# Edge sort of a four-layer graph network: ranks moved from the counting pass into the pass that makes the positions

**Trace summary.** The page is one execution under the profiler, slowest core; times in us unless marked ns, Lnnn a source line. Parts: engine busy times, 40 slices in busy tenths (PEclk is TensorE's granted clock), DMA queues, the critical chain, the costliest instruction groups (busy, mean ns, idle before and its releaser), DMA issues.

```text
span 6341.2 us, 81977 instructions
## 1 busy us (share of the span) xinstructions
PE 4729.9 (75%) x22785; PEld 3301.5 (52%) x22785; DVE 4611.1 (73%) x5602; ACT 2162.9 (34%) x3980; POOL 3439.1 (54%) x3112
## 2 busy tenths in 40 slices
PE   7624999996999633577774767777778999964548
PEld 4313888885888533233333656666656555451213
DVE  9893776446999699899996888888875000159796
ACT  5622434443655134455552222222205000133223
POOL 0077877777777777899994777777730000000000
PEclk6657999998999855899996888788888999967777
DMA  9995444447999899622255666666641444136574
GB/s 228 248 236 109 139 140 139 140 136 236 309 307 311 262 336 332 207 80 71 71 143 169 217 211 219 217 214 219 218 91 52 150 153 153 36 85 217 176 230 127
DMA packets 695979, 1161.89 MB, mean 183 GB/s; under 512 B 268057, under 2 KB 483588, under 8 KB 681701
## 3 DMA queue, kind: packets, MB, share of 16 engines
q1 hardware_dynamic: 329371, 539.69, 30.4%
q0 software_dynamic: 134656, 328.87, 17.0%
q10 hardware_dynamic: 231626, 289.16, 13.1%
HBM read 672.47 MB, written 484.93 MB: 183 GB/s over the span
## 4 chain that ended last, share of the span: by engine, by line
DVE 31%; PE 30%; POOL 18%; issue 12%; DMA 7%; SPq 1%; ACT 1%; DVEq 0%; ACTq 0%; POOLq 0%
POOL slots_by_block_pair L967 13%; PE psall L1556 10%; PE psall L1707 8%; DVE arena L2291 6%; DVE arena L2301 6%; DVE arena L2262 6%; DMA arena<-table_x,arena 5%; POOL arena L1000 4%; PE psall L1640 4%; DVE arena L2355 3%; DVE arena L2518 3%; DVE arena L1931 1%; POOL idle L969 1%; PE psall L1671 1%; PE psall L1479 1%
## 5 line engine op out<-in xcount | busy, mean ns | idle before, releaser
L989 POOL DMA_INDIRECT slots_by_src<-arena,pos_s x806 | 1391.4, 1726 | 254.3 <-issue 235.3
L1000 POOL DMA_INDIRECT arena<-table_x,arena x856 | 953.7, 1114 | 365.5 <-issue 244.4
L967 POOL DMA_INDIRECT slots_by_block_pair<-arena x806 | 833.4, 1034 | 557.4 <-DVE arena L2042 290.5
L1617 PE MATMUL psall<-arena 128*65 128x313 f32 (+1 forms) x2800 | 868.0, 453 | 262.0 <-DVE arena L2301 262.0
L1640 PE MATMUL psall<-arena 128*125 128x256 f32 x1712 | 582.1, 513 | 354.2 <-DVE arena L2355 354.2
L1159 ACT ACTIVATE arena<-psall 128x500 f32<-128x500 f32 (+3 forms) x668 | 306.6, 466 | 1379.4 <-PE psall L1652 1055.2
L1523 PE MATMUL psall<-shared_w,arena 128*128 128x256 f32 x3264 | 751.2, 383 | 1.6 <-DVE arena L2194 1.6
L1617 PEld LDWEIGHTS psall<-arena 128*65 128x65 f32 (+1 forms) x2800 | 337.4, 130 | 791.6 <-DVE arena L2301 404.8
L1640 PEld LDWEIGHTS psall<-arena 128*125 128x125 f32 x1712 | 441.7, 265 | 471.4 <-DVE arena L2355 374.1
L1556 PE MATMUL psall<-arena 128*128 128x250 f32 x2880 | 625.3, 376 | 68.6 <-DVE arena L2241 42.0
L1523 PEld LDWEIGHTS psall<-shared_w,arena 128*128 128x128 f32 x3264 | 606.3, 191 | 76.3 <-DVE arena L2194 1.7
(11 more groups left out here) (331 smaller groups left out, 6959.0 us busy)
## 6 DMA issues: line engine op xcount, KB each, us to landing
arena<-slots_by_src SPq DMA_DIRECT2D x107, 1040.0 KB
filters<-arena ACTq DMA_DIRECT2D x204, 520.0 KB, 2.7
arena<-filters POOLq DMA_DIRECT2D x202, 520.0 KB, 6.0
slots_by_src<-shared_on SPq DMA_DIRECT2D x8, 9230.0 KB, 86.2
weights_out<-arena ACTq DMA_DIRECT2D x125, 320.0 KB, 3.0
arena<-counts SPq DMA_DIRECT2D x50, 781.5 KB, 4.4
counts<-arena ACTq DMA_DIRECT2D x125, 312.5 KB
weights_in<-arena ACTq DMA_DIRECT2D x125, 312.5 KB
```

The lines of the kernel that those rows point to most:

```text
L967: G.indirect_dma_start(slots_c, bass.IndirectOffsetOnAxis(ap=pos_c[:, j, q:q + 1], axis=0), rec_c[:, c, :], None).then_inc(s["scattered_c" ...
L989: G.indirect_dma_start(slots_s, bass.IndirectOffsetOnAxis(ap=pos_s[:, c:c + 1], axis=0), ring_s[:, g % SLOTS, c % TG, :], None).then_inc(r ...
L1000: G.indirect_dma_start(hg[:, f % 2, j, :], None, t_x1, bass.IndirectOffsetOnAxis(ap=pay_s[:, f % 2, j, S_IDX:S_IDX + 1].bitcast(I32), axis ...
L1617: last = MM(ps[gat_bank(n, wn, h_, c)][0:F + 1, 0:z - a], rows, g["e1"][:, q % g["RE"], a:z], start=(b == 0), stop=(b == NT - 1))
```

**Starting point.**

- time, median of 3 runs (lowest, highest): 6336.28 us (6331.66, 6352.36)
- span of the profiled execution, on the profile's own clock: 6341.2 us
- busy in the span: PE 4729.9, PEld 3301.5, DVE 4611.1, ACT 2162.9, POOL 3439.1 us
- mean granted TensorE clock: 0.842 of full speed
- chain that ended last, largest lines: POOL L967 (scatter of the records) 13%, PE L1556 (count pass) 10%
- blank fill of the second slot list: 12 DMAs, about 9230 KB each, 86 us from issue to landing
- DMA engines' mean busy share, 114 to 277 us / 320 to 560 / 560 to 900: 1.03 / 0.98 / 0.40

**Computes.**

```python
# L0: attention, 4 heads
e = leaky_relu(a_src[src] + a_dst[dst], 0.2)
ex = exp(e - segment_max(e, dst)[dst])
out = segment_sum(h[src] * (ex / segment_sum(ex, dst)[dst]), dst) + bias
...
# L1: filters from the edge attributes
filt = silu(rbf @ Wf1 + bf1) @ Wf2 + bf2
agg = segment_sum(x[col] * filt, row)
...
# L2: weighted sums both ways
a_in  = segment_sum(feat_in[src] * iw, dst)
a_out = segment_sum(feat_out[dst] * ow, src)
...
# L3: two more attention layers like L0, with one head
```

**Patch.**

- The first pass now only counts: it turns the source one-hots alone, and makes the counts of each column. TensorE counts the source blocks of each lane from the turned one-hots (`lane_counts`); VectorE's block counts are gone.
- Ranks come in a joint pass with the positions: per group, destination one-hots are built once more and turned, shared buckets found, ranks reduced, start places multiplied and picked with the same destination one-hots. Start places have three PSUM banks instead of eight.
- GpSimd copies the four columns of the records.
- The later set of small weights is loaded ahead of the blank fill, which is cut into 24 pieces: 14 where it was, ten between the attribute loads of the filters' steps.
- The pair list and its tables are loaded without a wait for the filters' stores; the count pass on TensorE waits for the filters itself.

```diff
 F_STEPS, W_STEPS, AHEAD = NG // F_G, T1 // CT_G, 3
+FILLS, FILLS_EARLY = 24, 14
 
 GATE_TILES = 4
 GW = GATE_TILES * P
...
 
-            for n in range(12):
-                a, b = T * n // 12, T * (n + 1) // 12 + n // 11
+            for to, frm in W_MORE:
+                sp.dma_start(to, frm).then_inc(s["w_more"], 16)
+
+            def blank(n):
+                a, b = T * n // FILLS, T * (n + 1) // FILLS + n // (FILLS - 1)
                 sp.dma_start(vs[:, a:b, :], fill_s.unsqueeze(1).to_broadcast([LANES, b - a, S_REC]))\
                   .then_inc(s["blank_s"], 16)
 
+            for n in range(FILLS_EARLY):
+                blank(n)
             sp.wait_ge(s["ends_out"], 1)
             sp.dma_start(d_ends, bends[0:NT, :]).then_inc(s["ends_in"], 16)
             sp.wait_ge(s["r_end"], 1)
             for a, b in lanes_of(P):
                 sp.dma_start(xs0[a:b], by_node(x)[a:b]).then_inc(s["in_x"], 16)
-            for to, frm in W_MORE:
-                sp.dma_start(to, frm).then_inc(s["w_more"], 16)
 
             av = edge_attr_20[0:(LANES - 1) * EC, :].rearrange("(p e) c -> p e c", e=EC)
             a_last = edge_attr_20[(LANES - 1) * EC:E, :].unsqueeze(0)
@@ -757,6 +763,8 @@
             sp.dma_start(ends_b, d_ends.rearrange("s d -> (s d)").partition_broadcast(LANES)).then_inc(s["ends_in"], 16)
             for it in range(2, FILTERS):
                 attr_load(it)
+                if it % 2 == 0 and FILLS_EARLY + it // 2 - 1 < FILLS:
+                    blank(FILLS_EARLY + it // 2 - 1)
...
               .then_inc(s["tab_out"], 16)
@@ -767,9 +775,6 @@
                     sp.wait_ge(fst[sl], 16 * (EP // GE_C))
 
 
-            filters_done()
-            for to, frm in W_LATE:
-                sp.dma_start(to, frm).then_inc(s["w_next"], 16)
             sp.wait_ge(s["tab_out"], 32)
             sp.dma_start(tables, d_tab).then_inc(s["tab_in"], 16)
             sp.wait_ge(s["as_out"], 16)
@@ -777,6 +782,9 @@
             for n in range(12):
                 cut = slice(n * (T1 // 12), (n + 1) * (T1 // 12))
                 sp.dma_start(pay_c[:, cut, :], vc[:, cut, :]).then_inc(s["cb_pay"], 16)
+            filters_done()
+            for to, frm in W_LATE:
+                sp.dma_start(to, frm).then_inc(s["w_next"], 16)
 
             sp.dma_start(by_block[:, HEADS - 1, :, 0:P], scores_of(HEADS - 1)).then_inc(s["as_in"], 16)
 
...
 
+            pool.wait_ge(s["split"], 1)
+            G.tensor_copy(rec_c[:, :, C_S], s_lo[:, 0:EC])
+            G.tensor_copy(rec_c[:, :, C_D], d_lo[:, 0:EC])
+            pool.wait_ge(s["in_ew"], 16 * 6)
+            G.tensor_copy(rec_c[:, :, C_OW], ew2[:, 0:EC])
+            settle(G.tensor_copy(rec_c[:, :, C_W], ew[:, 0:EC]))
+            pool.sem_inc(s["split"], 1)
             pool.wait_ge(s["blank_c"], 16 * 12)
-            pool.wait_ge(s["q_rec"], 1)
             for b in range(Q_BATCH):
                 pool.wait_ge(s["q_pos"], b + 1)
                 for j in range(Q_CUT[b], Q_CUT[b + 1]):
...
+            pool.wait_ge(s["blank_s"], 16 * FILLS)
             def own_load(g):
                 pool.wait_ge(fst[g % SLOTS], 16 * (g // SLOTS + 1))
                 if g >= SLOTS:
...
 
-            def turn_copies(g):
-                act.wait_ge(s["r_turn"], 2 * g + 1)
-                A(flat(sqt[:, 4 * g:4 * g + 4, :]), ps[0], ACT.Copy).then_inc(s["r_tcp"], 1)
-                act.wait_ge(s["r_turn"], 2 * g + 2)
+            for g in range(QG):
+                act.wait_ge(s["r_turn"], g + 1)
+                A(flat(sqt[:, 4 * g:4 * g + 4, :]), ps[g % 2], ACT.Copy).then_inc(s["r_tcp"], 1)
+                act.wait_ge(s["r_cnt"], g + 1)
+                A(flat(bt[:, 1 + 4 * g:5 + 4 * g, :]), ps[2 + g % 2][:, 0:4 * NT], ACT.Copy).then_inc(s["r_tcp"], 1)
+
+            def turned_copy(g):
+                act.wait_ge(s["r_turn"], QG + g + 1)
                 if g >= 3:
                     act.wait_ge(s["r_same"], 4 * (g - 2))
                 A(flat(dqt[:, g % 3, :, :]), ps[1], ACT.Copy).then_inc(s["r_tcp"], 1)
-                act.wait_ge(s["r_cnt"], g + 1)
-                A(flat(bt[:, 1 + 4 * g:5 + 4 * g, :]), ps[2 + g % 2][:, 0:4 * NT], ACT.Copy).then_inc(s["r_tcp"], 1)
 
             def shared(g):
...
 
-            for g in range(NQ // 4 + 1):
-                if g < NQ // 4:
-                    turn_copies(g)
-                if g:
-                    shared(g - 1)
-
-            for n in range(NQ // QP):
+            def spread_parts(n):
                 act.wait_ge(s["q_part"], n + 1)
                 if n >= 2:
                     act.wait_ge(s["q_mm"], QP // 2 * (n - 1))
@@ -1042,6 +1052,16 @@
                     quarter = slice(32 * q, 32 * (q + 1))
                     A(spread[quarter, n % 2, :, q, :], parts[quarter, n % 2, :, :, :].rearrange("p j k d -> p j (k d)"),
                       ACT.Copy).then_inc(s["q_sp"], 1)
+
+            turned_copy(0)
+            for g in range(QG):
+                if g + 1 < QG:
+                    turned_copy(g + 1)
+                if g == 0:
+                    spread_parts(0)
+                shared(g)
+                if g % 3 == 0 and g // 3 + 1 < NQ // QP:
+                    spread_parts(g // 3 + 1)
 
             def normalised(it, sl, to, rows=None):
...
 
-            pe.wait_ge(s["consts"], 3)
-
-            def turn_onehots(g):
+            pe.wait_ge(s["consts"], 2)
+
+            def turned_onehots(to, g, a):
+                for j in range(4):
+                    last = MM(to[:, LANES * j:LANES * (j + 1)],
+                              sd[:, g % 3, a, j, :, :].rearrange("p q k -> p (q k)"), idnh[:, :],
+                              start=True, stop=True)
+                return last
+
+            def turn_sources(g):
                 pe.wait_ge(s["r_built"], 2 * g + 2)
-                for a in range(2):
-                    if g:
-                        pe.wait_ge(s["r_tcp"], 3 * (g - 1) + a + 1)
-                    for j in range(4):
-                        last = MM(ps[a][:, LANES * j:LANES * (j + 1)],
-                                  sd[:, g % 3, a, j, :, :].rearrange("p q k -> p (q k)"), idnh[:, :],
-                                  start=True, stop=True)
-                    last.then_inc(s["r_turn"], 1)
+                if g >= 2:
+                    pe.wait_ge(s["r_tcp"], 2 * (g - 2) + 1)
+                turned_onehots(ps[g % 2], g, 0).then_inc(s["r_turn"], 1)
 
             def column_counts(g):
                 if g >= 2:
-                    pe.wait_ge(s["r_tcp"], 3 * (g - 2) + 3)
+                    pe.wait_ge(s["r_tcp"], 2 * (g - 2) + 2)
                 for j in range(4):
                     for q in range(4):
                         last = MM(ps[2 + g % 2][32 * q:32 * (q + 1), NT * j:NT * (j + 1)], sd[:, g % 3, 0, j, q, :],
                                   sd[:, g % 3, 1, j, q, 0:NT], start=True, stop=True, tile_position=(0, 32 * q))
                 last.then_inc(s["r_cnt"], 1)
 
+            def lane_counts(g):
+                pe.wait_ge(s["r_tcp"], 2 * g + 1)
+                for j in range(4 * g, 4 * g + 4):
+                    last = MM(ps[4][:, 0:NT], sqt[:, j, :], fold[:, 0:NT], start=(j == 0), stop=(j == NQ - 1))
+                if g == QG - 1:
+                    last.then_inc(s["r_cnt"], 1)
+
+            for g in range(QG + 1):
+                if g < QG:
+                    turn_sources(g)
+                    column_counts(g)
+                if g:
+                    lane_counts(g - 1)
+
+            def turn_destinations(g):
+                pe.wait_ge(s["r_built"], 2 * QG + g + 1)
+                if g:
+                    pe.wait_ge(s["r_tcp"], 2 * QG + g)
+                turned_onehots(ps[1], g, 1).then_inc(s["r_turn"], 1)
+
             def shared_buckets(g):
 
-                pe.wait_ge(s["r_tcp"], 3 * g + 2)
+                pe.wait_ge(s["r_tcp"], 2 * QG + g + 1)
                 for pair in ((0, 1), (2, 3)):
                     for q in pair:
                         if g:
...
 
-            for g in range(NQ // 4 + 1):
-                if g == NT + 1:
-
-                    pe.wait_ge(s["cnt_ready"], 1)
-                    MM(ps[2][:, 256:256 + NT], utri[:, :], cnt[:, :], start=True, stop=True)
-                    MM(ps[2][:, 320:320 + NT], ones[:, :], cnt[:, :], start=True, stop=True)\
-                        .then_inc(s["prefix_ready"], 1)
-                if g < NQ // 4:
-                    turn_onehots(g)
-                    column_counts(g)
-                if g:
-                    shared_buckets(g - 1)
-
-            pe.wait_ge(s["r_dve"], 1)
-            pe.wait_ge(s["r_tcp"], 3 * (NQ // 4))
-            MM(ps[0][:, 0:NT], sel_all, tot_f, start=True, stop=True)
-            MM(ps[0][:, 32:32 + NT], sel_low, tot_f, start=True, stop=True).then_inc(s["r_pe"], 1)
-            pe.wait_ge(s["r_dve"], 2)
-            MM(ps[1][:, 0:1], sel_blk, ends[:, NT - 1:NT], start=True, stop=True).then_inc(s["r_pe"], 1)
-
```

(176 more changed lines are left out.)

**After the run.** The kernel now needs 2.2% less time.

| | before | after |
|---|---|---|
| time, median (lowest, highest), 4 runs each | 6342.08 us (6331.66, 6352.36) | 6200.66 us (6194.38, 6203.64) |
| ratio to before, 95% interval | | 0.978 (0.9763, 0.9797) |
| profiled execution: time, span | span 6341.2 us | 6199.59 us, span 6197.5 us |
| busy, VectorE / TensorE / GpSimd | 4611.1 / 4729.9 / 3439.1 us | 4570.0 / 4764.3 / 3413.6 us |
| chain that ended last, largest line | scatter of the records, 13% | filters' last matmul line L1562, 11% |

A forecast was written before the change was run, and what follows sets the result against it. Scatters and filters both end at the count pass; with the scatters moved off the path, the filters bind. Counting 117 us earlier, with 7 us taken for late fills, gave 6336 - 110 = 6226 us, range 6170 to 6290.

The forecast's parts named there:

- Before, the scatters decided: Ahead of the count pass at 1500.0 us: scatters' last landing at 1471.5 and filters' end at 1446.5; the scatters move first.
- The scatters' start: GpSimd's 806 scatters: start near 145 us instead of 302.5, at 1.45 us each end near 1320, off the path.
- The end of the positions: VectorE ends positions near 437 us instead of 467.8, about 30 us saved after the joint pass's own stalls.
- stalls of the joint pass: PE, ACT and VectorE hand groups round: 6 us a group estimated; at 9, with late fills holding attribute loads, 6370 us.
- The waits for ranks: 16.0 us of waits beside the rank reduces; most of them were to be saved before positions end.
- x behind the fill: x statistics waited until 545.2 us behind all fills; with 14 of 24 ahead, 35 us allowed, they start near 472.
- The filters' start: TensorE's filters start 73 us earlier, following the x statistics, and end near 1373 us.
- The late fills: Ten late fills among the filters compete with their loads and stores, costing 7 us.
- The gap behind the filters: Between filters and count pass, 53 us shrink to some 10, tables and pairs already loaded; counting begins near 1383.
- Behind the count pass: Everything after the count pass moves along with it: 6336 - 110 = 6226 us.

**Why the prediction came out right, and which of its terms were off.**

The main cause, by the runs: two queues of work ended close together ahead of the count pass, GpSimd's 806 scatters (last at 1471.5 us before) and TensorE's filters (last at 1446.5), and the change moved both, by about 150 and 97 us. The count pass started at 1366.0 instead of 1500.0 us, 134 of the 141 us gained. Neither alone would have done. Early filters alone brought nothing: with the changed kernel's scatters held to their old start the ratio was 1.0000, and with the fill's split alone in the old kernel 1.0004. Early scatters alone (with the new order of the loads kept) brought a third: with the whole fill ahead of x again, so that the filters started at 598.9 us and not at 494.0 (592.9 before), the ratio was 0.9921, about 50 us.

- **Before, the scatters decided.** The prediction put both queues on the path and dealt with the scatters first; the trace before shows that they ended last. In its chain, the pair load, the copies of the pairs' weights into PSUM and the one-hots follow the last scatter, and the count pass starts 53 us behind the last filter (start, us, what):

```profile
1480.89 10.08 DMA arena<-slots_by_block_pair
1491.63 2.81 DVE psall L2226 x3
1494.47 1.72 DVE arena L2235
...
1500.01 2.03 PE psall L1556 x4
```

  The prediction's 1471.5 us for the last landing is the start of that transfer; it took 2.1 us more.
- **The scatters' start.** Predicted near 145 us and an end near 1320 (145 and 1169 us make 1314); measured 131.7 and 1321.8. That the end came out within 2 us is partly luck: the start was 13 us too late, and the 806 scatters took 1190 us and not 1169, 7.6 us of it a wait for the second batch of positions. The ranks' 126.7 us with 16.0 us of waits, and the block counts, did leave the stretch ahead of the scatters. That the scatters would be off the path afterwards was right, but by little: with the scatters held, the count pass came 29 us behind the last one, so that 1321.8 would have let it start near 1351, only 15 us ahead of the 1366.0 that it had.
- **The end of the positions.** Predicted 437 instead of 467.8 us, 30 us saved; measured 424.1, 43.7 us saved. This term was undersized by 13 us. The prediction set the work saved off against stalls of the joint pass (ranks and positions in one), and they hardly came: VectorE was busy for 285.7 of its 304 us, and the ranks came at 5.7 us a group where 6 was the estimate. The waits for ranks, most of which were to go, shrank only from 16.0 to 12.8 us. With the block counts put back on VectorE the positions ended at 461.7, 37.6 us later, so that most of the 43.7 us are the counts that TensorE now makes.
- **x behind the fill.** Right in its mechanism, though x was not the load that VectorE waited for longest. From the end of the positions to the x statistics the old kernel took 77.4 us, the new one 21.0 (predicted 35); with the whole fill ahead of x it was 124.9 us, and the ratio went from 0.978 to 0.9921. VectorE's longest wait for a load in this stretch (us in total, times, longest), in the kernel before, after, and after with the whole fill ahead of x:

```profile
DVE arena L2075 <- DMA arena<-in_L_gnn_ad_g: 58.6, 1, 58.6
```

```profile
DVE arena L2132 <- DMA arena<-in_edge_attr: 2.9, 1, 2.9
```

```profile
DVE arena L2132 <- DMA arena<-in_edge_attr: 107.0, 1, 107.0
```

  Before, it was for the later set of small weights (`W_MORE`), issued behind x, and SyncE issued x only at 507.2 us, behind the fill; after, it is for the first tile of edge attributes, also issued behind x. The change moved those weights ahead of the fill as well. With the fill's split alone in the old kernel, and the weights still behind x, the stretch took 30.3 us, so the split made most of the gain and the weights' place some 9 us. The Trainium skill, page "DMA: Bandwidth & Descriptors", section "Queues, rings and completion order", says that each DMA engine takes the descriptors of a ring in their order. No run here shows this order by itself: with the whole fill ahead, SyncE issued x only at 522.7 us, 41 us behind the last piece (481.9), so that the late issue and the order cannot be told apart.
- **The filters' start** is the sum of the two: 98.9 us earlier (43.7 + 56.4, less 1.2 between the statistics and the first filter), where 73 were predicted. It is the largest miss in the sum, 26 us: 13 at the positions and 14 at the loads behind the fill, less that 1.2.
- **The late fills.** The prediction took 7 us for the ten pieces among the filters; the filters took 855.1 us against 853.6, so 1.5. That is no more than traces differ: 852.4 us with no piece among the filters, 853.4 to 856.6 in the other runs of the changed kernel's variants. The windows' view of 390 us from about the first filter on, before and after (stretch and its length, busy us (instructions) of PE, PEld, DVE, ACT and POOL, PEclk, DMA share, GB/s), shows a DMA share twice as high and TensorE still busy nearly throughout:

```profile
592.00:982.00 390.00, 390.00 (x2043) 323.83 (x2042) 282.46 (x464) 155.58 (x372) 306.64 (x315) 0.99 0.44 138
```

```profile
490.00:880.00 390.00, 387.58 (x2037) 321.61 (x2038) 283.77 (x464) 156.71 (x374) 304.61 (x313) 1.00 0.93 259
```

- **The gap behind the filters.** Predicted to shrink from 53 to 10 us; measured 16.9. The chain of the kernel after, from the last filters on (start, us, what), holds a store of the filters, which VectorE waits for before it reuses their place, and then the copies of the pairs' weights (L2256) and the first one-hots (L2265 to L2271), for all of which 10 us are too few:

```profile
1342.61 6.92 PE psall L1562 x32
...
1350.43 6.33 DMA filters<-arena
...
1357.65 2.82 DVE psall L2256 x3
1360.49 1.72 DVE arena L2265
1362.21 1.67 DVE arena L2267
1363.88 1.64 DVE arena L2271
1365.51 0.52 issue
1366.03 15.17 PE psall L1595 x60
```

  With the old order of the loads the gap was 37 us and the time 19.2 us more; the other part of the shrinkage, about 16 us, is put down to the scatters, which no longer end last; no run shows it by itself.
- **Behind the count pass** everything was taken to move along, and the count pass's start accounts for 134.0 of 141.4 us. The remaining 7 us stay open: from the count pass's end to the span's end two traces of the changed kernel have 4179.3 and 4193.0 us, the one of before 4189.6.

In sum 110 us were predicted and 141 measured: +26 at the filters' start, +5 at the late fills, -7 at the gap, +7 behind the count pass.

**What to carry to other kernels.**

Where two queues meet at one stage, write down the end of each and the slack between them before a change is priced: moving the one that ends first is worth nothing alone (ratios 1.0000 and 1.0004 here), moving the one that ends last is worth only what the other lets through (0.9921), and the gain of moving both (0.978) ends at the slower one. Read which load a stage waits for last: here it was not x but small loads issued behind it. A bulk transfer that nobody needs yet should not stand in the issue queue ahead of a small load that a stage waits for; in pieces amid a stage bound by TensorE it cost next to nothing here. Work that a matmul can do as a by-product (the lane counts) is worth what it takes off the engine that sets the pace.

**What the runs showed of the hardware that was not expected.**

Issuing the fill held SyncE itself: in the run with the whole fill ahead of x, nine pieces of about 4.7 MB took 179.7 us to issue from 322 us on, 20 us each, about 234 GB/s, where all queues together moved 237 to 244 GB/s. In the kernel before, a piece of 9.2 MB took 39 us. So not only the transfers but also the issue of everything behind them waits. And doubling the DMA share beside the filters, from 0.44 to 0.93, went with 1.5 us more in 854, no more than traces differ.
